# The attention mask added for both batches at once, in four matmuls with a 128-column stationary part

## The edit

The mask is added for both batches of a tile at once: one matmul per bank with a stationary part of 64 rows x 128 columns, where there were two of 64 x 64 on different column halves of the array. The selector `row_select` now holds the unit matrix twice side by side, and GpSimd fills both copies in the same two instructions before the loop. The score matmuls are as before.

```diff
-        row_select = sb("row_select", [P, S], BF16)
+        row_select = sb("row_select", [P, 2, S], BF16)
...
-                pool.affine_select(out=row_select[rows, :], in_=row_select[rows, :], compare_op=ALU.not_equal,
-                                   fill=1.0, base=0, pattern=[[1, S]], channel_multiplier=-1)\
+                pool.affine_select(out=row_select[rows, :, :], in_=row_select[rows, :, :], compare_op=ALU.not_equal,
+                                   fill=1.0, base=0, pattern=[[0, 2], [1, S]], channel_multiplier=-1)\
                     .then_inc(rows_selected, 1)
...
-                for b in range(2):
-                    for g in range(G):
-                        rows = slice(g % 2 * S, (g % 2 + 1) * S)
-                        pe.matmul(bank[g][b * S:(b + 1) * S, 0:J * S], row_select[rows, :],
-                                  mask_bias[rows, :].unsqueeze(1).to_broadcast([S, J, S]),
-                                  start=True, stop=False, tile_position=(g % 2 * S, b * S))
+                for g in range(G):
+                    rows = slice(g % 2 * S, (g % 2 + 1) * S)
+                    pe.matmul(bank[g][:, 0:J * S], row_select[rows, :, :].rearrange("p b s -> p (b s)"),
+                              mask_bias[rows, :].unsqueeze(1).to_broadcast([S, J, S]),
+                              start=True, stop=False, tile_position=(g % 2 * S, 0))
                 for b in range(2):
                     for g in range(G):
```

## The computation

```python
q, k, v = heads(layernorm(x) @ Wq.T), heads(ctx @ Wk.T), heads(ctx @ Wv.T)
logits = einsum('bhqd,bhkd->bhqk', q, k) * HD ** -0.5
masked = where(mask, logits, -1e9)              # mask: [query, key]
weights = softmax(masked) * mask
weights = weights / maximum(weights.sum(-1), 1e-9)
x = x + einsum('bhqk,bhkd->bhqd', weights, v).reshape(...) @ Wo.T
```

## The kernel as it stood

| | before |
|---|---|
| median of 3 runs | 305.8 us (304.74 to 308.24) |
| profiled execution, time | 303.83 us |
| its span in the profile | 302.1 us |
| mean granted TensorE clock | 0.985 |
| PE busy | 270.5 us (90%), 4713 matmuls |
| DVE busy | 219.5 us (73%) |
| ACT busy | 158.2 us (52%) |
| POOL busy | 158.8 us (53%) |

### One profiled run, no edit

One profiled execution on the slowest core, in us unless ns is written; L12 is line 12 of the kernel. 1 busy time (PEld: TensorE's weight loads), 2 busy tenths in 40 slices (PEclk: granted clock), 3 DMA queues, 4 the chain that ended last, 5 costly groups with the idle time before them and its releaser, 6 DMA issues.

```text
span 302.1 us, 11359 instructions
## 1 busy us (share of the span) xinstructions
PE 270.5 (90%) x4713; PEld 227.3 (75%) x4713; DVE 219.5 (73%) x486; ACT 158.2 (52%) x310; POOL 158.8 (53%) x316
## 2 busy tenths in 40 slices
PE   3699999899999899986699999789968999999990
PEld 2477777678777677765577888679858999998890
DVE  4968999789988788886665778987526777675420
ACT  3167777767767777787543336223234444453220
POOL 5544555355544355688371143121487877666651
PEclk9979999999999999999999999999989999999998
DMA  6931333233333232002225011101032323332236
GB/s 182 282 95 41 109 110 101 79 89 110 109 106 107 70 100 71 4 2 80 72 66 151 1 37 35 35 2 37 18 79 78 46 39 45 31 28 26 26 28 69
DMA packets 27875, 21.13 MB, mean 70 GB/s; under 512 B 2528, under 2 KB 24800, under 8 KB 27824
## 3 DMA queue, kind: packets, MB, share of 16 engines
q1 hardware_dynamic: 23072, 17.12, 19.8%
q0 software_dynamic: 4752, 3.28, 8.8%
HBM read 14.23 MB, written 6.16 MB: 68 GB/s over the span
## 4 chain that ended last, share of the span: by engine, by line
PE 57%; DVE 14%; DMA 10%; issue 8%; POOL 5%; ACT 3%; POOLq 0%; SPq 0%; DVEq 0%; ACTq 0%
PE turned_probs L669 10%; DMA out_rows<-ye,to_row 8%; PE bank L684 6%; PE scores L661 6%; PE turned_probs L811 5%; PE scores L780 4%; PE scores L782 4%; PE scores L781 4%; PE bank L640 4%; PE scores L655 4%; PE bank L636 2%; POOL out_rows L611 2%; PE bank L700 2%; PE bank L637 2%; DVE gated L1312 2%
## 5 line engine op out<-in xcount | busy, mean ns | idle before, releaser
L977 ACT ACTIVATE silu<-scores 128x512 f32<-128x512 f32 (+1 forms) x60 | 32.3, 540 | 77.9 <-PE scores L782 77.8
L1312 DVE TENSOR_TENSOR gated<-silu,scores 128x512 f32<-128x512 f32 (+1 forms) x60 | 36.8, 614 | 37.9 <-ACT silu L977 37.8
L511 POOL TENSOR_TENSOR k_masked<-qk,slot_mask 128x512 f32<-128x512 f32 x32 | 33.3, 1041 | 51.6 <-issue 36.6
L780 PE MATMUL scores<-unit_parts,w_high 128*128 128x512 f32 (+1 forms) x120 | 48.4, 403 | 4.6 <-DVE unit_parts L1158 3.8
L897 ACT ACTIVATE probs_t<-turned_probs 128x1024 f32<-128x1024 f32 x32 | 32.8, 1025 | 31.1 <-PE turned_probs L669 31.1
L1085 DVE TENSOR_REDUCE row_max<-scores 128x16 f32<-128x1024 f32 x32 | 39.2, 1224 | 13.2 <-PE scores L661 11.9
L811 PEld LDWEIGHTS turned_probs<-w_sb,gated 128*128 128x128 f32 x336 | 43.0, 191 | 5.1 <-DVE gated L1312 3.0
L811 PE MATMUL turned_probs<-w_sb,gated 128*128 128x128 f32 x336 | 43.9, 275 | 2.4 <-DVE gated L1312 2.4
L782 PE MATMUL scores<-unit_parts,w_low 128*128 128x512 f32 (+1 forms) x120 | 44.1, 367 | 0.0
L781 PE MATMUL scores<-unit_parts,w_high 128*128 128x512 f32 (+1 forms) x120 | 44.1, 367 | 0.0
L611 POOL DMA_INDIRECT out_rows<-ye,to_row x21 | 33.0, 1574 | 13.2 <-DMA out_rows<-ye,to_row 8.0
(11 more groups left out here) (191 smaller groups left out, 462.1 us busy)
## 6 DMA issues: line engine op xcount, KB each, us to landing
w_sb<-in_w SPq DMA_DIRECT2D x21, 256.0 KB, 2.8
xc_t<-in_turned SPq DMA_DIRECT2D x32, 128.0 KB, 2.2
out_rows<-x_sb SPq DMA_DIRECT2D x8, 256.0 KB, 2.3
normed<-t_low SPq DMA_DIRECT2D x4, 256.0 KB, 2.9
normed<-shared_room SPq DMA_DIRECT2D x4, 256.0 KB, 2.4
x_sb<-in_x SPq DMA_DIRECT2D x2, 256.0 KB, 3.7
x_sb<-in_x SPq DMA_DIRECT2D x1, 512.0 KB, 6.2
out_rows<-x_sb POOLq DMA_DIRECT2D x2, 256.0 KB, 4.5
```

Source lines behind the costliest of these rows:

```text
L780: pe.matmul(into, w_high[:, m % 2, k, columns], high, start=True, stop=False)
L1312: dve.tensor_tensor(gated[:, n % 2, f, 0:width], silu[:, f % 2, 0:width], bank[2 * (f % 2) + 1][:, 0:width], ALU.mult).then_inc(gated_read ...
```

## Timing with the edit

Faster: a run takes 0.59% less time than it did.

| | before | after |
|---|---|---|
| median of 20 runs | 305.97 us (303.27 to 309.00) | 303.78 us (302.12 to 305.86) |
| ratio of the times | | 0.9941, 95% interval 0.9917 to 0.9965 |
| profiled execution, time and span | 303.83, 302.1 us | 303.02, 301.2 us |
| instructions in the program | 11359 | 11103 |

By the ratio the kernel is 0.6% faster, 1.8 us (0.0059 x 306), with an interval of 1.1 to 2.5 us. The ratio leaves out slow executions (over 1.5% above the fastest of their kernel); the medians, which lie 2.2 us apart, are of all runs. The changed lines have moved: L655 is now L654, and the score matmuls L661 are L660.

What follows compares the result with a forecast made beforehand. TensorE was taken to bound the attention loop; 0.14 us a tile saved on the mask, 4.5 us for 32 tiles, less about a sixth, leaves 3.8 us and gives 302.0 us, range 299.8 to 305.6.

Steps and rivals of the forecast that it cites:

- the mask's own piece: Mask matmuls in each attention loop step: expected to fall from 0.35 to about 0.21 us, 0.14 us a tile.
- What sets the pace: Attention stage, 9 to 136 us: TensorE sets it, busy 121.12 of 127 us, with VectorE close behind.
- a price for each matmul: Mask and score matmuls: 0.040 us for each of 24 in a step, so four fewer give back 0.16 us.
- the bare stream of two passes: Lower bound for the new mask: each row half streams 2 x 256 columns, 0.21 us at 2.4 GHz.
- Most of it should arrive: Attention loop: VectorE's idle 0.35 us a tile exceeds the saving; about a sixth off 4.5 us leaves 3.8 us.
- The ways to the other side: Mask matmuls run one after another, 0.08 us a tile more, about 308.4 us; or VectorE wait; slower by over 1%: 0.08.
- The third outcome: Attention loop: TensorE's gain becomes a wait for VectorE, time stays near 305 us; chance for within 1%: 0.37.

## Afterwards

### Why the prediction was wrong in size

The forecast was 302.0 us from 305.8, a gain of 1.2%. Measured were 303.78 from 305.97 us, 0.6% by the ratio, 1.8 us (20 runs each): the direction is right, the time lies in the range of 299.8 to 305.6 us, and the gain is about half of the 3.8 us forecast. The cause in one line: the mask's own piece of a step, which was to give 0.14 us, gave 0.02, and most of the gain that did come is tied to the smaller number of TensorE instructions, which the forecast had not counted.

**What sets the pace: right for the kernel as it is.** The forecast took TensorE as the bound of the attention loop. The undisturbed step is nothing but TensorE pieces on the chain of waits, before (3.82 us) and after (3.80 us).

**The step that failed: a price for each matmul.** The term that was mis-sized is the gain of the mask's own piece. The forecast took a mean of 0.040 us over the mask and score matmuls of a step for a price of each, held it back only by the bare stream of two passes, and let the mask fall from 0.35 to 0.21 us, 0.14 us a step. It fell by 0.02 us, to 0.33. The array ran what fits side by side: before, four matmuls of 64 x 64 started within 20 ns of each other and four more about 0.13 us later; after, two of 64 x 128 and two more 0.12 us later. That is the same whole array for the same two passes of 256 columns, so the change had no stream to save. With the four taken from one row half, so that they could only follow each other, the piece grew to 0.54 us; with half the columns in each it shrank to 0.22; cut into eight with the same columns it stayed at 0.33. The count of matmuls does not appear in any of these; the columns streamed and a fixed 0.11 us do. The forecast had worked out the two passes as a floor for after, and had not asked whether before stood on the same floor. It then booked the fixed part, 0.11 us that is no stream, as if it could be saved. The Trainium skill, TensorEngine Tiling (Array Packing), section Tiling Modes, says that a 64 x 64 setting has four independent tiles and a 64 x 128 one has two; the trace agrees, with four and two running at once. The same section says that going over to another tiling drains the engine: here the score matmuls, on 32 rows x 64 columns, come 0.20 us after the last wave has started, 0.09 us more than its stream, which fits it. No run kept the tiling the same across that border, so the drain as the cause of the 0.11 us is not shown.

**Where the 1.8 us come from.** 31 x 0.02 = 0.6 us from the mask's own piece. The greater part is outside it, in steps that take longer than an undisturbed one: some in the middle of the loop, where TensorE stops within groups of matmuls that wait for no semaphore, some in its first two and last two steps. The forecast had no term for them. With each mask matmul cut in two, so that the streams and the 3.80 us step of the changed kernel stay and the number of TensorE instructions goes back to that of before, the median was 305.70 us against 303.61 for the changed kernel on the same chip, 2.1 us; over the eight of its twelve executions that the ratio goes by it was 304.78, 1.2 us. So the main cause of the measured gain is that there are eight TensorE instructions fewer in each step (four matmuls, four weight loads), worth 1.2 us by the executions that the ratios go by. That and the mask's piece, 1.2 + 0.6 = 1.8 us, give the gain; the 1.2 is uncertain by some 0.5 us (a standard error), and no run parts the four loads from the four matmuls.

**What the stops are: waits for instructions, as far as the traces go.** The profile's queue for instructions moved 38 packets before, 37 after, and 38 again with the matmuls cut in two, 0.62 MB / 38 = 16 KB each:

```profile
q8 instruction: 38, 0.62, 0.8%
```

```profile
q8 instruction: 37, 0.61, 0.8%
```

The first is of before, the second of after: 256 TensorE instructions fewer, one packet fewer. The Trainium skill, Advanced Engine Details and Errata, section ISA Cache, gives a line of 16 KB, 256 instructions; the packets here have that size. Number TensorE's records (matmuls, weight loads and its sequencer's) in order. In the nine profiles other than that of the kernel with added waits there are 33 stops of 0.15 us or more, from 14 to 131 us, before a matmul for which no semaphore stands, and every one is at record 193 + 256 x k or the next; before, for instance, at 4033, 4289 and 4801. Each ends 1.26 to 1.62 us after the packet of the same number k had landed, and nowhere in these loops does that record start earlier than 1.18 us after the landing. So a stop is the wait for the next 256 instructions. The long ones follow packets that started late: in the first profile of the changed kernel the three packets ahead of such stops started 3.1 to 3.8 us after the place before them was passed, where the median is 1.5. What makes a packet late, no run here shows.

This also fits how the savings were lost. Undisturbed, TensorE needs 4.27 us for 256 records before (229 in a step of 3.82 us) and 4.40 after (221 in 3.80). With the mask's waves doubled, 221 records in 4.01 us, it is 4.65 us and the idle time at these places in the loop adds up to 0.9 us (counted from 0.04 us up); after, 1.4 to 2.2 us in three profiles; before, 2.6; with half the streams, 4.27 (a step of 3.69 us) and 3.4 us; without the mask matmuls, 4.17 (213 records in 3.47 us) and 4.7 us. Over these, the less time 256 instructions take, the more TensorE waits for the next. The kernel with the matmuls cut in two, 4.25 us, had 2.1 and 1.1 us there, so of its longer loop only a part is seen as such stops, and the rest, in the first and last steps, stays open.

**"Most of it should arrive": also wrong.** The forecast held VectorE's idle time, 0.35 us a tile, to be room enough, and took off a sixth. With the mask matmuls taken out altogether, 0.33 us a step, the loop fell from 123.1 to 121.3 us, 1.8 us of a possible 10.2; with half the streams, 0.11 us a step, it did not fall at all. In both, stops in mid-group and, without the mask, at the head of the next group took the place of the time saved. In the other direction too less arrived than was put in: with all four mask matmuls from one row half, which doubles the waves, the loop grew by 4.5 of 6.5 us. So even a piece of 0.21 us, as forecast, would have shown little: with half the streams the piece did measure 0.22 us, and that kernel took 303.84 us.

**The ways to the other side.** The forecast feared that the wide stationary part would no longer overlap with its neighbour in the other row half, for 308.4 us. It did overlap (two at once). The kernel made to behave that way took 307.24 us, 1.0025 of the kernel before on the same chip (0.9967 to 1.0084), less than the forecast's 308.4 / 305.8 = 1.0085. The third outcome, TensorE's gain turned into a wait for VectorE, near 305 us, was not what held the time here, since TensorE's own step hardly gained. Without any mask matmul, of TensorE's stops from 20 to 128 us 1.0 us was put down to VectorE and 5.3 us to nothing that the profile shows.

### What to carry to other kernels

Before fewer, larger matmuls are written in place of small ones on parts of the array, count the waves on both sides: how many fit side by side, times the columns each streams. If that product is the same, only the spread of the starts is saved, here 0.02 of 0.35 us. A mean time per instruction over a group of overlapping matmuls is not a price, and a floor worked out for the new form has to be worked out for the old one as well. In a loop of many short TensorE instructions the number of instructions can be worth more than their own time, here 1.2 us (2.1 over all executions) for 256 of them, against 0.6 us from the work itself; a kernel that restores the count at the same streams tests it.

### What the runs showed of the hardware

- Waits on semaphores that have long been reached are not free on TensorE. Nine of them between two transposes ended the overlap: 0.44 us from start to start in place of 0.13, and 394.52 us for the kernel in place of 303.18; the mean granted clock fell to 0.904 as well.
- TensorE can stop for 0.2 to 0.95 us in the middle of a run of matmuls without a semaphore, and at the same instruction of the program in one execution after another. The profile calls it "issue". In nine profiles all 33 such stops of 0.15 us or more lay at places that are multiples of 256 TensorE instructions apart, and ended 1.26 to 1.62 us after a 16 KB packet of the instruction queue had landed. The amount differs between kernels that do the same work with another number of instructions, so such stops should be compared before a small gain is put down to the work that was changed.
- A matmul of 64 rows x 256 bfloat16 columns showed the same median duration with 64 and with 128 stationary columns, 269 ns, and its weight load became shorter, 103 ns for 64 columns and 93 ns for 128.
